# Mixture-of-experts FFNs on one core: two tiles written out ahead of the loop, the tails counted between them, and conditional flags read together

**Trace summary.** One profiled execution on the slowest core, in us unless ns is written; L12 is line 12 of the kernel. 1 busy time (PEld: TensorE's weight loads), 2 busy tenths in 40 slices (PEclk: granted clock), 3 DMA queues, 4 the chain that ended last, 5 costly groups with the idle time before them and its releaser, 6 DMA issues. The chain is left out here.

```text
span 2979.9 us, 87647 instructions
## 1 busy us (share of the span) xinstructions
PE 2621.1 (88%) x27348; PEld 2231.9 (75%) x27349; DVE 1660.9 (56%) x4620; ACT 1566.4 (53%) x3494; POOL 1721.9 (58%) x1932
## 2 busy tenths in 40 slices
PE   5659999999998585788888888879859999999997
PEld 4539999989998353677777777746638998999997
DVE  7853333333332585899999999948833333333332
ACT  4424444444443463798998998933314444444443
POOL 6754444444444353688888888837744444444444
PEclk7569999999999798999999999989969999999999
DMA  8512333333333487344444444335413333333332
GB/s 263 185 62 47 50 47 49 49 48 50 49 47 52 127 215 162 90 97 92 98 91 111 91 98 98 80 117 178 158 24 52 48 50 48 48 50 48 49 49 46
DMA packets 430349, 254.38 MB, mean 85 GB/s; under 512 B 251671, under 2 KB 407960, under 8 KB 429978
## 3 DMA queue, kind: packets, MB, share of 16 engines
q1 hardware_dynamic: 364760, 179.57, 24.0%
q0 software_dynamic: 60800, 72.93, 14.8%
q10 hardware_dynamic: 4674, 0.54, 0.1%
HBM read 162.30 MB, written 98.97 MB: 88 GB/s over the span
## 5 line engine op out<-in xcount | busy, mean ns | idle before, releaser
L1174 DVE SCALAR_TENSOR_TENSOR ffn_hT<-ffn_psH,ffn_hT 128x512 f16<-128x512 f32 x544 | 376.1, 692 | 1011.2 <-ACT ffn_hT L1136 1011.2
L1070 PE MATMUL ffn_psH<-ffn_xT,const_w 128*128 128x256 f16 x6528 | 736.1, 273 | 0.0
L1084 PE MATMUL ffn_psY<-const_w,ffn_hT 128*128 x6528 | 734.9, 273 | 0.0
L1070 PEld LDWEIGHTS ffn_psH<-ffn_xT,const_w 128*128 x6528 | 639.2, 98 | 75.7 <-issue 1.3
L1084 PEld LDWEIGHTS ffn_psY<-const_w,ffn_hT 128*128 128x128 f16 x6528 | 638.7, 98 | 72.4
L1136 ACT ACTIVATE ffn_hT<-ffn_psH 128x512 f16<-128x512 f32 x544 | 324.6, 597 | 232.0 <-PE ffn_psH L1070 231.7
L1147 ACT ACTIVATE ffn_y<-ffn_psY,ffn_entry 128x256 f32<-128x256 f32 x272 | 114.2, 471 | 626.3 <-PE ffn_psY L1084 619.9
L1897 ACT ACTIVATE att_prob<-att_psS,att_shift 128x192 f32<-128x192 f32 x1024 | 347.8, 423 | 79.4 <-DVE att_probG L1961 77.9
L1683 POOL TENSOR_TENSOR att_probT<-att_prob,att_probT 128x512 f16<-128x512 f32 x320 | 370.8, 1159 | 25.6
L1017 POOL DMA_INDIRECT scratch_acc<-ffn_y,ffn_entry x136 | 218.9, 1609 | 171.8 <-ACT ffn_y L1147 148.5
L1017 POOL DMA_INDIRECT out<-ffn_y,ffn_entry x136 | 217.9, 1603 | 169.0 <-ACT ffn_y L1147 147.3
(11 more groups left out here) (193 smaller groups left out, 4279.4 us busy)
## 6 DMA issues: line engine op xcount, KB each, us to landing
att_k<-scratch_ks SPq DMA_DIRECT2D x192, 96.0 KB
route_w<-in_L_ffn_W SPq DMA_DIRECT2D x16, 1024.0 KB, 7.1
att_v<-scratch_vs SPq DMA_DIRECT2D x32, 408.0 KB, 3.4
scratch_vs<-qkv_vrow SPq DMA_DIRECT2D x16, 544.0 KB, 4.2
att_v<-scratch_vs SPq DMA_DIRECT2D x32, 272.0 KB, 3.8
att_v<-scratch_vs SPq DMA_DIRECT2D x64, 136.0 KB, 3.6
route_x<-in_L_attn_hidden_states SPq DMA_DIRECT2D x16, 512.0 KB, 8.3
scratch_acc<-in_L_attn_hidden_states SPq DMA_DIRECT2D x16, 512.0 KB
```

The costliest lines, as they stand in the source:

```text
L1070: ins = pe.matmul(psH[f2][:, f * SLOTS:(f + 1) * SLOTS], w1[:, wh, k * FFN + col:k * FFN + col + P], xT[b][xh][:, k, :], start=(k == 0 and ...
L1084: ins = pe.matmul(psY[b][:, h * D:(h + 1) * D], hT[b][hh][:, f, h * P:(h + 1) * P], w2[:, wh, f * D:(f + 1) * D], start=(f == 0 and (wh, h ...
L1174: dve.scalar_tensor_tensor(hT[b][1][:, 2 * f2:2 * f2 + 2, :].rearrange("p f n -> p (f n)"), psH[f2][:, :], 0.0, hT[b][0][:, 2 * f2:2 * f2 ...
```

**Starting point.**

| | us |
|---|---|
| measured, median of 3 runs | 2987.75 |
| measured, lowest to highest | 2983.49 to 2991.12 |
| the profiled execution's own time | 2981.7 |
| its span in the trace | 2979.9 |
| PE busy in the span | 2621.1 (88%) |
| POOL busy | 1721.9 (58%) |
| DVE busy | 1660.9 (56%) |
| ACT busy | 1566.4 (53%) |

**Computes.**

```python
def ffn(x, Wr, W1, W2):                       # x: 8192 x 256
    probs = softmax(x @ Wr)                   # 8 experts
    topk_probs, topk_experts = top_k(probs, 2)
    cap = ceil(t * 2 * 1.25 / 8)
    for e in range(8):
        mask = topk_experts == e
        gate = sum(where(mask, topk_probs, 0.0))
        vals, idx = top_k(where(any(mask), gate, -inf), cap)
        g = where(isfinite(vals), vals, 0.0)
        h = relu(x[idx] @ W1[e]) @ W2[e]
        y = y.at[idx].add(g[:, None] * h)

x = x + 0.5 * ffn(layernorm(x), Wr, W1, W2)
x = x + attention(layernorm(x), ...)
x = x + 0.5 * ffn(layernorm(x), Wr, W1, W2)
```

**Patch.** Only the FFN phase is touched. Where the tails are handled (the second FFN), tiles 0 and 1 stand ahead of the loop, which has 31 turns left, and the 32 counting matmuls and the last four VectorE operations of the tails move into tile 0: on TensorE behind the W1 matmuls and the transposition of tile 1, on VectorE behind the split of the hidden values. The comparison results get 8 buffers in place of 2, so that VectorE no longer waits for the counting. In both FFNs the 7 flags are read one after another ahead of the conditional tiles, and the idle matmuls are 28 and 4 in place of 32 and 8. SyncE's order is as it was.

```diff
-STIR_FIRST, STIR, STIR_FFN = 12, 8, 32
+STIR_FIRST, STIR, STIR_FFN, STIR_TURN = 12, 8, 28, 4
@@ ffn_phase
-        under = [m.sb(f"under{b}", [P, HALVES, SLOTS], BF16) for b in two]
+        under = [m.sb(f"under{e}", [P, HALVES, SLOTS], BF16) for e in range(EXPERTS)]
@@ tile_loop(eng, body, between=None)
-        with eng.Fori(0, FULL_TILES // 2) as i:
+        peeled = 0 if spare_rows else 1
+        for n in range(2 * peeled):
+            body(n, n // 2, n % 2)
+        with eng.Fori(peeled, FULL_TILES // 2) as i:
             for b in two:
                 body(2 * i + b, i, b)
+        used = [eng.value_load(c["in_use"][0:1, n:n + 1], min_val=0, max_val=1) for n in range(FULL_TILES, TILES)]
         if between is not None:
             between()
         for n in range(FULL_TILES, TILES):
-            used = eng.value_load(c["in_use"][0:1, n:n + 1], min_val=0, max_val=1)
-            with eng.If(used > 0):
+            with eng.If(used[n - FULL_TILES] > 0):
                 body(n, n // 2, n % 2)
@@ gpsimd, tile
-                if isinstance(n, int):
+                if isinstance(n, int) and n >= FULL_TILES:
                     landed(n)
@@ tensor, tile
                 if follows(n, 1):
                     turn_tokens(i + b, 1 - b)
+                if not spare_rows and isinstance(n, int) and n == 0:
+                    count_under()
                 pe.wait_ge(y_ready[b], i)
@@ tensor, count_under
-                                            under[e % 2][:, h, n * P:(n + 1) * P], one[:, :],
+                                            under[e][:, h, n * P:(n + 1) * P], one[:, :],
@@ tensor
             stir(STIR_FFN)
             turn_tokens(0, 0)
-            if not spare_rows:
-                count_under()
-            stir(STIR)
+            stir(STIR_TURN)
             tile_loop(pe, tile)
@@ vector, tile
                         ALU.max, ALU.subtract).then_inc(h_lo[f2], 1)
+                if not spare_rows and isinstance(n, int) and n == 0:
+                    finish_tails()
                 if follows(n, 1):
                     tokens_lo(i + b, 1 - b)
@@ vector, fill_tails
                 for e in range(EXPERTS):
-                    if e >= 2:
-                        dve.wait_ge(under_summed, e - 1)
                     for h in two:
-                        ins = dve.tensor_scalar(under[e % 2][:, h, :], number[:, :], before[:, e, h:h + 1], None,
+                        ins = dve.tensor_scalar(under[e][:, h, :], number[:, :], before[:, e, h:h + 1], None,
                                                 ALU.is_ge)
                     ins.then_inc(under_ready, 1)
+
+            def finish_tails():
+                link = Chain(dve, counting, 2)
                 dve.wait_ge(under_summed, EXPERTS)
                 link(dve.tensor_tensor(other[:, :, :], psY[1][:, 0:EXPERTS * HALVES].rearrange(
...
```

**Forecast.** TensorE was taken to run without a gap in the FFNs, so only the starts and ends of the two phases could move. The terms +5 - 1 - 5 summed to about -1 us: 2986 us, range 2978 to 2994.

**After the run.** Run time stayed within half a per cent, up by 0.32%.

| | before | after |
|---|---|---|
| median, us | 2986.11 (9 runs) | 2994.87 (9 runs) |
| lowest to highest, us | 2981.04 to 2991.12 | 2991.92 to 3000.64 |
| span in the trace, us | 2979.9 | 2994.1 |

The changed kernel is slower: ratio 1.0032, 95% interval 1.0023 to 1.0041, or 8.8 us by the medians.

The account below looks back on a forecast made before the run.

Parts of the forecast that it names:

- the flags as a gain: End of each FFN: reading three unused tiles' flags earlier may save 2 to 3 us per FFN, -5 in the sum.
- The two tiles ahead of the loop: Second FFN's start: tile 0 starts about 7.8 us earlier, but TensorE idles some 11 us for tile 2; loses about 5 us.
- The 32 counting matmuls: Second FFN, tile 0: counting of about 2 us, within a chain putting VectorE's numbers 2.7 us later, at about 2219.8.
- The slow clock behind the idle time: Second FFN's start: TensorE's clock falls after idling some 11 us; the slow start was counted as 2.5 us.
- The idle matmuls: First FFN's start: fewer idle matmuls give up to 0.9 us, -1 in the sum.
- The way to the slower side that was named: TensorE's clock stays low through tile 0, counting and tails 5 us later, flags bring nothing: about 2997 us; slower by over 0.3%: 0.08.

**Why the prediction was wrong.**

The main cause of the measured outcome: TensorE reads the seven flags one after another between the loop and the first conditional tile, at about 0.65 us each, and its array stands still for 3.8 us in each of the two FFNs. With this part alone put into the kernel before, the time rose by 7.8 us (2991.88 beside 2984.05); with it alone taken out of the changed kernel, the time was that of the kernel before (2984.03 beside 2984.05, ratio 1.0000, interval 0.9991 to 1.0008).

- **The step that failed: the flags as a gain.** The prediction put the flags down as 2 to 3 us saved per FFN, because the three unused tiles' flags are no longer read at the end. The price at the place where the reads went was left out: the step from the last loop tile (63) to the first conditional one (64) grew from 11.0 to 14.9 us. The forecast sum had -5 us for the flags of both FFNs; the trace shows +3.88 - 0.95 in the first and +3.87 + 1.66 - 0.9 in the second (1.66 is the clock, below), together about +7.6. The gain was too large too: on GpSimd's queue the three reads were worth 1.7 us per FFN (2.3 us from the branch behind the last tile in use to the DRAIN with them, 0.6 without, in every run), and 0.95 and 0.9 were left of it because the last scatters landed 0.7 us later in the profiled execution.
- **Why a read that cost nothing before costs 0.65 us now.** Before, each conditional tile read one flag and one expert number on TensorE, and the step stayed at 10.92 us, with 0.08 us more at the first of them. TensorE's sequencer runs ahead of its array: the first of the seven reads starts at 914.3 us, 1.8 us before the last matmul of tile 63 ends at 916.1. Two reads just fit into that lead; seven and the expert number do not: from 914.3 to the start of tile 64 at 919.9 are 5.6 us, of which 1.8 are covered and 3.8 are not. Read twice, 14 flags made the step 19.6 us, 0.68 us for each added read. The Trainium skill (Advanced Engine Details and Errata, Sequencer Loop) says that the sequencer pushes engine instructions into a queue and executes control instructions itself; the trace agrees, with 1.8 us of matmuls that still ran from the queue while the first reads were made. The Trainium skill (Advanced Engine Details and Errata, Engine Queue Depths) gives TensorE 64 entries. At 5.40 / 48 = 0.11 us for a matmul with its weight load, the lead of 1.8 us is by estimate about 16 of each, some 32 instructions, about half of that depth; no run shows that the queue's depth sets the lead.
- **The clock behind the wait.** In the second FFN the W1 matmuls of tile 64, after the wait, ran with a granted clock of 0.71, part of them at 1.2 GHz, and took 7.08 us in place of 5.41; the next step was 1.66 us longer. In the first FFN a wait of the same length left the clock at 2.4 GHz (granted clock 1.00, 5.41 us); why was not settled. The prediction had looked for a fall of the clock only at the start of the second FFN.
- **The two tiles ahead of the loop: right that nothing is kept, too dear by 3 us.** The prediction said that the earlier start of tile 0 in the second FFN is lost again, because tile 2's list entries are loaded only after SyncE has written the tails (the numbers for the unused slots) and waited; the trace shows that, with TensorE idle for 10.80 us where some 11 were forecast. ScalarE's wait of 17.14 us for tile 0's entries, which queue behind the same writes, was not in the prediction. The prediction put the loss at about 5 us; 1.6 us were measured (43.86 us before, 45.47 after, from the first idle matmul to tile 2). The 32 counting matmuls were taken as 2 us and took 0.94, and tile 0 itself started 10.4 us after the first idle matmul, about 1 us sooner than forecast (2211.3 - 2199.88 = 11.4). So the tails were ready 0.8 us later and not 2.7 (both counted from the first idle matmul, 17.23 us before and 17.99 after), and tile 2's transposition came 0.2 us later. The slow clock behind the idle time cost about 1.4 us (transposition 1.12 and W2 6.41 in place of 0.66 and 5.40), not 2.5.
- **The idle matmuls: right.** With four fewer ahead of the first FFN's first transposition and four fewer behind it, tile 0 starts 10.49 us after the first idle matmul in place of 11.32, so 0.83 us earlier, where up to 0.9 was forecast. In the other runs with the fewer ones it is 10.4 to 11.0 us, and 11.86 in the one with the old numbers.
- **The way to the slower side that was named did not happen.** It was that the clock stays low through tile 0 of the second FFN; tile 0's W1 block took 5.41 us, the length of a block at 2.4 GHz. The time came out slower for another reason.
- **What four other engines' reads cost.** With only TensorE's flags read apart again, tile 64 started on time, but ScalarE, held for 3.97 us by its own seven reads, made the next step 12.76 and 12.22 us in place of 10.92. In the changed kernel that cost lies hidden under TensorE's longer wait: there the next step is 10.92 us in the first FFN, where the clock stayed up. The ends, from the last scatter to the next phase or the end, were 8.57 and 8.5 us in that run, 11.57 and 10.95 with all flags apart. Two things set them apart: the reads, 1.7 us in every run, and the landing of the last scatters, which GpSimd waits for: from the end of the last one to the branch behind it, 2.4 to 4.2 us over the six traces. With TensorE's flags apart, the time was 2984.36 us in its one run, that of the kernel before: the shorter ends about make up for the longer steps.

**What to carry to other kernels.**

A read of a flag into a register is free only while the engine's queued work covers it; so count how many stand in a row on the bounding engine, and compare their time with how far its sequencer runs ahead (here 0.65 us a read, 1.8 us of lead). Moving scalar work "out of the way" of a tail moves it onto the path if the new place lies between two dense blocks; one read per tile was all but hidden here, seven at once were not. And an earlier start of one engine was worth nothing while the loads of the tile after next still queued behind the same chain.

**What the runs showed of the hardware that was not expected.**

A flag's read on TensorE's queue is 0.30 us of load, 0.15 us of register work and 0.02 us of range test, and the next one starts 0.65 us after it, so 0.18 us of the pitch are in no record. A wait of 3.8 us on TensorE let the clock fall in some places and not in others: in the changed kernel's second FFN and in both FFNs of the kernel before with the flags together (7.08 us for the block behind it), but not in the changed kernel's first FFN (5.41 us).

Of the 10 us between the last scatter and the end of an FFN's phase, 5.13 are one DRAIN on GpSimd's queue, the same in both FFNs of the kernel before, the changed kernel and the four runs of the experiments. Neither the change nor the prediction looked at it.
